# A recommendation tower: one table's product for half of the samples, two more gathers, and the last layer 1 in two halves

**Profiler page.** One profiled execution on the slowest core, in us unless ns is written; L12 is line 12 of the kernel. 1 busy time (PEld: TensorE's weight loads), 2 busy tenths in 40 slices (PEclk: granted clock), 3 DMA queues, 4 the chain that ended last, 5 costly groups with the idle time before them and its releaser, 6 DMA issues.

```text
span 136.3 us, 2523 instructions
## 1 busy us (share of the span) xinstructions
PE 106.7 (78%) x927; PEld 84.4 (62%) x927; DVE 77.3 (57%) x181; ACT 62.4 (46%) x168; POOL 63.4 (47%) x70
## 2 busy tenths in 40 slices
PE   5993999665420299999999733795999999999992
PEld 2462788444200157786888622693999998898880
DVE  4778998093000629999997200383771806887401
ACT  3759640610002956873905400372655547558220
POOL 8787778787775808784784876035000000000000
PEclk9999599999955559999999995599599999999999
DMA  4999989995121174851141211002000001000000
GB/s 98 297 355 342 301 224 313 348 361 180 43 58 57 42 233 128 247 165 48 54 111 53 72 47 49 19 5 58 5 0 24 1 6 21 2 5 0 0 0 1
DMA packets 8972, 14.90 MB, mean 109 GB/s; under 512 B 2340, under 2 KB 3904, under 8 KB 8832
## 3 DMA queue, kind: packets, MB, share of 16 engines
q1 hardware_dynamic: 6896, 10.68, 24.0%
q0 software_dynamic: 1920, 3.94, 10.0%
q10 hardware_dynamic: 144, 0.13, 0.4%
HBM read 14.47 MB, written 0.00 MB: 106 GB/s over the span
## 4 chain that ended last, share of the span: by engine, by line
PE 71%; issue 15%; another core or an unknown queue 7%; DVE 3%; ACT 2%; POOL 0%; POOLq 0%; DVEq 0%; ACTq 0%
PE gram_ps L694 17%; PE gram_ps L696 16%; PE gram_ps L639 15%; PE layer_ps L647 9%; PE layer_ps L668 6%; PE turn_ps L606 4%; PE turn_ps L682 2%; DVE one_hot L519 2%; PE turn_ps L647 1%; ACT hidden_t L456 1%; ACT pairs L443 1%; PE gram_ps L647 1%; DVE table_lo L508 1%; PE layer_ps L677 0%
## 5 line engine op out<-in xcount | busy, mean ns | idle before, releaser
L372 POOL DMA_INDIRECT rows<-in_gathered_tables,row_at x60 | 60.5, 1009 | 30.1 <-issue 17.3
L694 PE MATMUL gram_ps<-one_hot,table_hi 128*128 128x512 f32 x94 | 41.1, 438 | 16.3 <-DVE one_hot L519 8.5
L696 PE MATMUL gram_ps<-one_hot,table_lo 128*128 128x512 f32 x94 | 39.6, 421 | 0.9 <-issue 0.9
L519 DVE TENSOR_SCALAR one_hot<-hot_ids_sb,row_ids 128x1024 fp32r<-128x1024 int16 (+1 forms) x52 | 35.2, 710 | 5.0 <-PE gram_ps L696 2.6
L694 PEld LDWEIGHTS gram_ps<-one_hot,table_hi 128*128 128x128 f32 x94 | 18.9, 201 | 25.4 <-DVE one_hot L519 11.6
L548 DVE COPY pairs<-gram_ps 27x128 f32<-27x128 f32 (+3 forms) x76 | 19.7, 259 | 22.9 <-PE gram_ps L639 22.0
L639 PE MATMUL gram_ps<-features_t 128*59 128x54 f32 x512 | 21.6, 240 | 7.8 <-issue 7.6
L508 DVE TENSOR_TENSOR table_lo<-table_sb,layer_ps 128x512 fp32r<-128x512 f32 (+1 forms) x25 | 16.1, 645 | 17.9 <-issue 17.8
L639 PEld LDWEIGHTS gram_ps<-features_t 128*59 128x59 f32 x512 | 19.2, 153 | 10.7 <-issue 10.2
L443 ACT COPY pairs<-gram_ps 27x128 f32<-27x128 f32 (+3 forms) x68 | 15.9, 234 | 17.1 <-PE gram_ps L639 16.4
L696 PEld LDWEIGHTS gram_ps<-one_hot,table_lo 128*128 128x128 f32 x94 | 19.1, 203 | 6.1 <-issue 2.9
(11 more groups left out here) (42 smaller groups left out, 29.8 us busy)
## 6 DMA issues: line engine op xcount, KB each, us to landing
table_sb<-in_hot_tables SPq DMA_DIRECT2D x22, 256.0 KB, 3.4
hot_ids_sb<-in_hot_ids SPq DMA_DIRECT2D x5, 256.0 KB
w_pairs_sb<-in_w_pairs SPq DMA_DIRECT2D x1, 1024.0 KB
rows<-in_gathered_tables,row_at POOLq DMA_INDIRECT x60, 2.5
w_dense_sb<-in_w_dense SPq DMA_DIRECT2D x1, 512.0 KB
w_sb<-in_w SPq DMA_DIRECT2D x1, 512.0 KB
table_sb<-in_hot_tables SPq DMA_DIRECT2D x3, 128.0 KB, 2.2
dense_sb<-in_dense_f SPq DMA_DIRECT2D x1, 256.0 KB
```

The source lines that it names most:

```text
L372: pool.indirect_dma_start(rows[:, p % rows_ring, m, :], None, gathered_tables, bass.IndirectOffsetOnAxis(ap=row_at[:, t, at:at + 1], axis= ...
L519: nc.vector.tensor_scalar(one_hot_at(g, c)[:, 0:size, :], hot_ids_sb[:, g % ids_ring, 0:size, :], row_id(g, c), None, ALU.is_equal).then_i ...
L694: nc.tensor.matmul(hot_bank(g, t), piece_columns(table_hi, q, c), one_hot_at(g, c)[:, t, :], start=(c == 0), stop=False)
L696: last = nc.tensor.matmul(hot_bank(g, t), piece_columns(table_lo, q, c), one_hot_at(g, c)[:, t, :], start=False, stop=(c == GROUP_PARTS[g] ...
```

**Old kernel.**

| what | value |
|---|---|
| time, median of 3 runs | 137.61 us (137.19 to 138.26) |
| time of the profiled execution | 137.89 us, its span 136.3 us |
| TensorE matmul busy | 106.7 us, 78%, 927 instructions |
| TensorE weight load busy | 84.4 us, 62% |
| VectorE busy | 77.3 us, 57% |
| ScalarE busy | 62.4 us, 46% |
| GpSimd busy | 63.4 us, 47%, 60 of its 70 instructions are gathers |
| HBM read | 14.47 MB, 106 GB/s over the span |
| share of the chain that ended last | TensorE 71%, "issue" 15%, unknown queue 7% |

**Reference program.**

```python
e = jnp.stack([tbl_0[ids[:, 0]], ..., tbl_25[ids[:, 25]]], axis=1)      # (512, 26, 128)
combined = concatenate([dense[:, None, :], e], axis=1)                   # (512, 27, 128)
interactions = einsum('bfd,bgd->bfg', combined, combined)                # 27 x 27 per sample
z = concatenate([dense, interactions[:, iu, ju]], axis=1)                # 128 + 351
h = concatenate([z, dense], axis=1)                                      # 607
h = maximum(h @ W_top1 + b_top1, 0.0)                                    # 512
h = maximum(h @ W_top2 + b_top2, 0.0)                                    # 256
y = h @ W_top3                                                           # (512, 1)
```

**Modification.** Table 0 leaves group 0 and becomes a group of its own at the end, group 6. Its ids, one-hot rows and matmuls now cover the samples from 256 on; for samples 0 to 255 it is gathered, one more gather in the first pass of tile 0 and of tile 1 (62 in all). The groups become (1), (2, 3), (7, 13), (16, 19), (21, 23), (25), (0), with 8, 10, 8, 8, 8, 8 and 10 parts. Pass 8 is turned at the end of group 5, and the turn of pass 9 moves from the table products to behind `products(1)`. All placements of hot tables are ScalarE's. Between the later stages the order of turns, products and layers is changed on TensorE and ScalarE. The last tile's layer 1 is computed in two halves of 64 samples, three quarters of the first half ahead of the turn of the last pass.

```diff
-HOT_GROUPS = ((0,), (2, 3), (1, 7), (13, 16), (19, 21), (23, 25))
-GROUP_PARTS = (10, 10, 8, 8, 8, 8)
+HOT_GROUPS = ((1,), (2, 3), (7, 13), (16, 19), (21, 23), (25,), (0,))
+GROUP_PARTS = (8, 10, 8, 8, 8, 8, 10)
+LATE = 256
...
-        return ((0, 2), (2, 4), (6, 4))
+        return ((0, 2), (2, 4), (6, 2))
...
-GATHERS = SINGLE + UNITS_PER_TILE * GROUPS
-TURN_BEHIND = {(1, 4): 0, (1, 9): 1, (2, 3): 2, (2, 7): 3, (3, 3): 4, (3, 7): 5, (4, 3): 6, (4, 7): 7, (5, 3): 8, (5, 7): 9}
+GATHERS = 1 + SINGLE + UNITS_PER_TILE * GROUPS
+TURN_BEHIND = {(1, 4): 0, (1, 9): 1, (2, 3): 2, (2, 7): 3, (3, 3): 4, (3, 7): 5, (4, 3): 6, (4, 7): 7, (5, 7): 8}
...
+        def early(p):
+            return p // PASSES * P < LATE
         def gathers_of(p):
-            return SINGLE if p % PASSES == 0 else GROUPS
+            return SINGLE + early(p) if p % PASSES == 0 else GROUPS
...
+        def first_sample(g):
+            return LATE if g == n_groups - 1 else 0
...
-        spare = gram_ps[:, 1, quads // 2:quads // 2 + 2, :].rearrange("p q c -> p (q c)")
-        last_layer1_at = [layer1_ps[:, 0:P], turn_ps[:, 0, 0:P], turn_ps[:, 1, 0:P], spare]
+        last_layer1_at = [gram_ps[:, b, q:q + 2, :].rearrange("p q c -> p (q c)") for b, q in ((0, quads // 2), (1, quads // 2), (0, quads // 2 + 2), (1, quads // 2 + 2))]
...
-                    for first, end in ((0, BLOCK), (BLOCK, batch)) if g == n_groups - 1 else ((0, batch),):
-                        for t in range(1 if g == n_groups - 1 else len(HOT_GROUPS[g])):
-                            act.copy(features_t[:, first // 2:end // 2, 1 + hot_table(g, t), :],
+                    first = first_sample(g)
+                    for t in range(len(HOT_GROUPS[g])):
+                        act.copy(features_t[:, first // 2:batch // 2, 1 + hot_table(g, t), :],
...
-                dve.wait_ge(part_used, len(PARTS))
-                for first, end in ((0, BLOCK), (BLOCK, batch)):
-                    nc.vector.tensor_copy(features_t[:, first // 2:end // 2, n_hot, :],
...
                         pe.wait_ge(hot_placed, n_hot - 1 + n)
-                        pe.wait_ge(last_placed, 1 + n)
...
+                def last_layer1(m, half):
+                    t, some = tiles - 1, slice(half * BLOCK, (half + 1) * BLOCK)
+                    pe.wait_ge(folded, pieces_through(t * P + (half + 1) * BLOCK))
+                    if m >= 2 and half == 1:
+                        pe.wait_ge(layer1_out, t * n1 + m - 1)
+                    for i in range(PAIR_PARTS):
+                        last = nc.tensor.matmul(last_layer1_at[m][:, some], w_pairs_sb[:, i, m * P:(m + 1) * P], pairs[:, t % 2, 0, i, some],
+                                                start=(i == 0), stop=(i == PAIR_PARTS - 1))
+                    if half == 1:
+                        last.then_inc(layer1_done, 1)
...
-                        nc.tensor.matmul(hot_bank(g, t), piece_columns(table_hi, q, c), one_hot_at(g, c)[:, t, :],
+                        nc.tensor.matmul(hot_bank(g, t)[:, first_sample(g):], piece_columns(table_hi, q, c), one_hot_at(g, c)[:, t, first_sample(g):],
...
                 products(0)
                 products(1)
+                turn_pass(pass_of(7))
+                products(2)
                 turn_pass(PASSES * 2)
+                products(3)
                 turn_pass(pass_of(8))
-                products(2)
                 turn_pass(pass_of(9))
-                products(3)
                 pe.wait_ge(w_joined, 16 * n_w_runs)
                 layer1(0, (0, 1, 2, 3))
-                turn_pass(pass_of(10))
                 products(4)
                 layer2(0)
+                turn_pass(pass_of(10))
                 turn_pass(pass_of(11))
                 layer1(1, (0, 1, 2, 3))
+                products(5)
+                layer2(1)
                 turn_pass(PASSES * 3)
-                products(5)
                 turn_pass(pass_of(12))
+                layer1(2, (0, 1))
                 turn_pass(pass_of(13))
-                layer2(1)
+                layer1(2, (2,))
                 products(6)
                 turn_pass(pass_of(14))
-                layer1(2, (0,))
+                layer1(2, (3,))
                 products(7)
-                layer1(2, (1, 2))
+                for m in range(n1 - 1):
+                    last_layer1(m, 0)
                 turn_last_pass()
-                layer1(2, (3,))
+                last_layer1(n1 - 1, 0)
                 products(8)
                 layer2(2)
                 for m in range(n1):
-                    layer1_pairs(tiles - 1, m, last_layer1_at)
+                    last_layer1(m, 1)
                 last_bias()
                 layer2(tiles - 1)
```

More of the change, by code:

```diff
@@ L50 @@
 PASSES = 1 + UNITS_PER_TILE
[L51 to L57 removed]
+GATHERS = 1 + SINGLE + UNITS_PER_TILE * GROUPS
+TURN_BEHIND = {(1, 4): 0, (1, 9): 1, (2, 3): 2, (2, 7): 3, (3, 3): 4, (3, 7): 5, (4, 3): 6, (4, 7): 7, (5, 7): 8}
+LOW_BEHIND = ((0, 1), (0, 3), (0, 5), (0, 6), (0, 7), (1, 0), (1, 2), (1, 4), (1, 5), (1, 7), (1, 9), (2, 0), (2, 2), (2, 5), (2, 7), (3, 0), (3, 2), (3, 5), (3, 7), (4, 0), (4, 2), (4, 5), (4, 7), (5, 1), (5, 4), (5, 7))
 WARM = (4, 3)
@@ L123, in dlrm_program @@
     passes = tiles * PASSES
-    widest = max(GROUPS, SINGLE)
+    widest = max(GROUPS, SINGLE + 1)
     assert hidden1 == 512 and 1 + n_hot + len(GATHERED) == FEATURES
@@ L181, in dlrm_program @@
         hi_made, hi_banked, lo_made, one_hot_made = sem("hi_made"), sem("hi_banked"), sem("lo_made"), sem("one_hot_made")
-        part_used, hot_placed, last_placed = sem("part_used"), sem("hot_placed"), sem("last_placed")
+        part_used, hot_placed = sem("part_used"), sem("hot_placed")
         dense_joined = [sem(f"dense_joined{t}") for t in range(tiles)]
@@ L200, in samples_of @@
             return (t * P, P) if h < 0 else (t * P + h * UNIT, UNIT)
+        def early(p):
+            return p // PASSES * P < LATE
         def gathers_of(p):
-            return SINGLE if p % PASSES == 0 else GROUPS
+            return SINGLE + early(p) if p % PASSES == 0 else GROUPS
         def tables_of(p):
-            return SINGLE if p % PASSES == 0 else GROUPS * TOGETHER
+            return SINGLE + early(p) if p % PASSES == 0 else GROUPS * TOGETHER
         def pass_columns(p):
             first, size = samples_of(p)
-            at = first_gathered if size == P else first_gathered + SINGLE
+            at = first_gathered - early(p) if size == P else first_gathered + SINGLE
             return features_t[:, first // 2:(first + size) // 2, at:at + tables_of(p), :]
@@ L228, in pair_block @@
             at = FEATURES * (j % 2)
-            src = gram_ps[32 * j:32 * j + FEATURES, n % 2, 0:nq, at:at + 2 * COLUMNS].rearrange("p q (h c) -> p h c q", h=2)
+            src = gram_ps[32 * j:32 * j + FEATURES, (n + 1) % 2, 0:nq, at:at + 2 * COLUMNS].rearrange("p q (h c) -> p h c q", h=2)
             return pairs[32 * k:32 * k + FEATURES, first // P % 2, :, 0:count, b:b + nq], src[:, :, k:k + 4 * (count - 1) + 1:4, :]
@@ L241, in row_id @@
         def row_id(g, c):
-            return row_ids[:, int(GROUP_PARTS[g] != GROUP_PARTS[-1]), c:c + 1]
+            return row_ids[:, int(GROUP_PARTS[g] == max(GROUP_PARTS)), c:c + 1]
+        def first_sample(g):
+            return LATE if g == n_groups - 1 else 0
         def tables_through(g):
@@ L297, in load_hot_ids @@
                         sp.wait_ge(one_hot_made, parts_through(g - ids_ring, GROUP_PARTS[g - ids_ring] - 1))
-                    sp.dma_start(hot_ids_sb[:, g % ids_ring, 0:size, :], hot_ids[:, first:first + size, :]).then_inc(hot_ids_in[g], 16)
+                    sp.dma_start(hot_ids_sb[:, g % ids_ring, 0:size, first_sample(g):], hot_ids[:, first:first + size, first_sample(g):]).then_inc(hot_ids_in[g], 16)
                 def load_piece(q):
@@ L354, in _ @@
                 nc.gpsimd.memset(ident[:, :], 0.0).then_inc(ident_zeroed, 1)
-                for kind, parts in enumerate((GROUP_PARTS[-1], max(GROUP_PARTS))):
+                for kind, parts in enumerate((min(GROUP_PARTS), max(GROUP_PARTS))):
                     nc.gpsimd.iota(row_ids[:, kind, 0:parts], pattern=[[1, parts]], base=0, channel_multiplier=parts,
@@ L370, in _ @@
                         for m in range(gathers_of(p)):
-                            at = m if h == 0 else SINGLE + (h - 1) * GROUPS + m
+                            at = m + (not early(p)) if h == 0 else 1 + SINGLE + (h - 1) * GROUPS + m
                             pool.indirect_dma_start(rows[:, p % rows_ring, m, :], None, gathered_tables,
@@ L409, in place_hot @@
                     act.wait_ge(part_used, parts_through(g, GROUP_PARTS[g] - 1))
-                    for first, end in ((0, BLOCK), (BLOCK, batch)) if g == n_groups - 1 else ((0, batch),):
-                        for t in range(1 if g == n_groups - 1 else len(HOT_GROUPS[g])):
-                            act.copy(features_t[:, first // 2:end // 2, 1 + hot_table(g, t), :],
```

(61 more changed lines are left out.)

**Predicted.** TensorE was taken to bound the table products, with VectorE nearly as full, and gathers to hold up the first products. 2.0 + 0.5 + 1.0 - 0.2 (two more transposes) - 0.2 = 3.1 us off 137.6: 134.5 us, range 132.0 to 138.0.

**After the run.** Change in run time: +5.4%.

The changed kernel is slower: 145.37 us median of 10 runs (143.27 to 147.72) against 137.4 us (135.56 to 138.7) for the kernel before, ratio 1.0545, 95% interval 1.0478 to 1.0613. At 137.4 us it stands for 7.5 us. The profiled execution of the changed kernel took 144.19 us, its span 142.4 us.

The account below looks back on a forecast made before the run.

Parts of the forecast that it names:

- The halves at 64 columns are, I estimate, 2.3 us each: At the end, the last tile's layer 1: 3.8 us whole, estimated at 2.3 us per 64-column half, 4.6 us together.
- the term of 0.2 us: Tail on TensorE, 98% busy from 100 to 130 us: 4.6 - 3.8 - 0.6 us of idle time = 0.2 us lost.
- Two more gathers fall in a time when GpSimd has slack: The two added gathers, 1.25 us each, were to fall where GpSimd has slack; no loss was counted for them.
- 20 x 0.115 = 2.3 us off that stretch: Table products on TensorE: table 0's 20 matmuls at half the columns; VectorE gives back about 1 us, so 2.0 us counted.
- the wait of 0.8 us: Between the last turn and the products: block 0 no longer waits for the last placement, 0.5 us gained.
- Gathers hold the products up, and pass 18's are kept back: 1 us gained: Second stage: pass 18's gathers held until block 1 is done; block 0 clear some 3 us sooner, 1 us gained net.
- The 2 us that block 2 was to lose: Second stage: block 2 slowed in turn by about 2 us, set against block 0's gain of some 3 us.
- The strongest way to a slower kernel: Gathers slow three blocks at half clock, 4 us more, idle stretch 2 us more: 140.5 us; slower by over 1%: 0.11.

**Why the prediction was wrong.**

The forecast was 134.5 us, 3.1 us faster; the kernel became 7.5 us slower, outside the range of 132 to 138 us.

**The main cause** is two parts of the change that were booked as nearly free: the last tile's layer 1 in two halves, and the two more gathers. With both taken out of the changed kernel it stands at 1.0042 (0.9983 to 1.0101) of the kernel before; with both in, at 1.0545 (1.0478 to 1.0613). With layer 1 undivided alone it took 142.42 us (1.031 by the medians), with the two gathers taken away alone, and another table's rows in their place, 141.37 us (1.0233, 1.015 to 1.0316).

By stages of the two traces (block n is `products(n)`, a turn is TensorE's transposing of a gathered pass): the first product starts 3.3 us later, 2.0 us come back up to block 4, and 5.0 us are lost between block 4 and block 8. With both parts taken out these are 2.5 us lost, 4.4 us gained and 2.9 us lost, so the forecast gain of 3.1 us would not have come without them either.

**"The halves at 64 columns are, I estimate, 2.3 us each": mis-sized.** A half took 3.79 us for 32 instructions, the same as the whole at 128 columns (3.8 us). Each instruction has its own load of 128 columns of weights, which lasts 192 ns on average at either width, overlapping the next; the stream goes at 118 ns an instruction at 64 columns and at 128. Halving the samples saved nothing and doubled the loads, so TensorE got 3.8 us more work in a stretch in which it had been 98% busy: the term of 0.2 us was 3.3 us net by the ratios with the gathers in, 2.6 us (1.0233 to 1.0042) with them out. The Trainium skill ("TensorE: Matmul & The Clock Gate", section "LDWEIGHTS (loading the stationary operand)") has the load's time go with the weights' columns, P / 1.2 ns, which is 107 ns for 128 by an estimate from it. The spacing of 118 ns at 128 columns is near it, the recorded 192 ns of a single load are not; for the 59-column weights of the products the same rule gives 49 ns, while 64 of them took 2.0 us, 31 ns each, and there the measurement decides.

**"Two more gathers fall in a time when GpSimd has slack": the step that failed.** GpSimd's idle time was no slack. Gathers run while the other engines wait, and what is added to them delays the others: in the changed kernel ScalarE took up TensorE's turn of pass 1, made at 24.4 us, only at 49.0 us, after GpSimd's unbroken run of gathers had ended at 45.7 us. Two unused gathers in the kernel before moved its first product from 77.6 to 80.4 us and its time by 1.6% (1.0062 to 1.0262). A ring of 7 passes of gathered rows instead of 9, which makes GpSimd pause earlier, made the first product start 7 to 9 us earlier in both kernels and brought the changed one to 1.0154. Without the two gathers the changed kernel too was ahead behind the idle stretch: the turn of pass 7 came at 68.7 us instead of 71.2, that of pass 8 at 72.7 instead of 77.7. It lost this lead at the last tables, where VectorE waited 5.0 us for freed one-hot buffers, and gained it again beside the products: blocks 0 and 1 took 4.7 us instead of 8.9, as three gathers and not six fell beside block 0. What holds the other engines up beside the gathers is not shown, and the pause is not the whole of it: in three of the traces pass 1 was placed in the middle of GpSimd's run, at 29.6 to 37.9 us.

**"20 x 0.115 = 2.3 us off that stretch", counted as 2.0 us: the matmuls got shorter, the stretch did not.** They went at 0.12 us each, and the wait of 0.8 us between them and the products, counted as 0.5 us gained, was gone. But from the turn of pass 7 to the first product it took 9.7 us, against 9.4 us (68.25 to 77.64) before, as VectorE waited 0.7 and 1.7 us for freed one-hot buffers. The ring holds 8 parts. With two tables to a part that is 7.4 us of TensorE's work (32 x 0.23), with one table 3.7, and with one table at half width 1.9, less than the 4 to 5 us after which VectorE took up the buffers that TensorE had freed. With the two gathers taken away the stretch was longer still, 12.1 us (11.4 with layer 1 undivided as well). With the parts of those groups packed two to a buffer it took 8.0 us, without either wait, and the ratio was 1.0431 (1.0316 to 1.0546), an interval that overlaps that of the changed kernel: the waits are shown to be the ring's, the gain at the end is not clear of noise.

**"Gathers hold the products up, and pass 18's are kept back: 1 us gained": right.** From the first product to layer 1 of tile 0 it took 19.9 us (80.95 to 100.80) against 21.2 us (77.64 to 98.82), 1.3 us less. Block 0 took 9.3 us with nine gathers beside it, 6.3 us with six, and 2.7 us with three; over all traces 7.4 to 10.3, 4.7 to 6.3 and 2.7 to 3.9 us. The 2 us that block 2 was to lose came as 0.3 us there and 0.9 us in block 3. The wrong step looks like the same effect, work of other engines held up beside gathers: I applied it to the second stage and not to the first, where the page showed an idle stretch with GpSimd at five to eight tenths throughout.

**The new order behind block 4.** Layer 1 of tile 2 moved ahead of block 7, where it no longer fills the wait for the last placement; with layer 1 of the last tile undivided TensorE waits 1.84 us there. With the two gathers taken out as well it takes 23.4 us from block 4 to block 8 (101.15 to 124.52), against 20.4 us before, and 2.5 us of this is waiting on TensorE, against 0.2 us before. I had counted nothing for that. So the first halves, 3.9 us of work there, cost 2 us net, as they filled this wait. The wait is in the trace; the order by itself was not tried.

The strongest way to a slower kernel named gathers that slow three blocks in a row, and a longer idle stretch, at 140.5 us. The longer stretch happened, and blocks 0 to 3 together did not get slower; the halves, the largest surprise, were in no rival.

**What to carry to other kernels.**

Before a matmul is cut along its moving columns, read the spacing of its instructions against its weight load: where the load sets the spacing, halves cost as much as wholes, and splitting pays only if it fills a wait longer than the added loads. Idle time on the engine that issues gathers is no slack if other engines stand still beside it; look whether long waits end when its run of instructions does, and try a shorter ring. Compare a milestone with the same milestone in a kernel whose edit cannot reach it, before a difference in it is read as an effect. A ring counted in parts holds less time when the parts get smaller, so its depth has to be looked at again with each change of their size.

**What the runs showed of the hardware.**

Work that TensorE had finished was taken up late by the other engines while GpSimd issued gathers without a break. The turn of pass 1 started at 24.4 us in the changed kernel and was copied at 49.03 us; with a ring of 7 it started at 24.3 and was copied at 40.72 us, each time 3.3 or 2.3 us after GpSimd had stopped (45.7 and 38.4 us). It does not always take the pause: with layer 1 undivided, which changes only the tail, the copy came at 35.21 us, and with the last one-hot parts packed at 29.59 us, both in the middle of a run of gathers that went on to 50.3 and 55.0 us.

```profile
29.59 0.48 ACT L402 COPY features_t<-turn_ps 128x384 f32<-128x384 f32 x1 [6.04 <-PE turn_ps L628]
```

Later, with shorter runs of gathers, the lag was up to 5.4 us (turn at 71.23 us, copy at 76.59 us). What holds the signal up is not shown: in most of these waits the profile calls the releaser "remote".

The kernel before became faster by a smaller ring, ratio 0.9762 (0.9682 to 0.9841; 0.986 by the medians), though all it changes is how far GpSimd may run ahead.

With layer 1 undivided, a wait of 1.84 us on TensorE in the tail was followed by layer 2 at half the speed (3.68 us for 8 instructions instead of 1.99), with the granted clock at 0.50, 1.2 GHz, from 128 to 130 us. With the two gathers taken away as well the same wait, 1.83 us, was followed by layer 2 in 1.99 us with the clock at its full level, so a wait of this length was followed by the lower level in one trace and not in the other.
